# Zeroed rows and expert weights issued in pieces, tables made in the first attention, last base made ahead, in a transformer layer with experts

## The chip, the cores and the metric

One core of one Trainium2 chip. The metric is the device time of one execution in microseconds; a kernel's time is the median of its runs. Before the change it is 676.67 us (three runs, 676.24 to 677.87).

## What is computed

Sixteen batches of 256 tokens with 128 features, all in float32. From `c`, each batch gets six modulation rows. Cut to what matters:

```python
mod = (silu(c) @ wmod).reshape(16, 6, 1, 128)            # sa, ca, ga, sb, cb, gb; |ga|, |gb| kept >= 0.25
h = layernorm(x) * (1 + ca) + sa
x = x + ga * attention_1(h, W, b)                        # one head of 128, causal
h = layernorm(x) * (1 + cb) + sb
h2 = h + attention_2(rmsnorm(h, g1), wq, wk, wv, wo)     # 16 query heads, 4 key heads of 64, rotary, causal
x = x + gb * (h2 + moe(rmsnorm(h2, g2)))
# moe: the top 2 of 8 experts by a softmax of two logits. An expert keeps its first 512 places, counted over all
# 4096 tokens; a token goes through one expert m (the larger of those that kept it):
# y = gelu(xf @ w2[m] * (xf @ w1[m])) @ w3[m], and each of its two slots is y, or xf itself where that slot was dropped
```

## The kernel before

**The loop.** A body handles pieces of several batches at once, so that engines overlap: the first attention (`a_` items) runs two batches ahead, the projections of the second one (`f_`) one batch ahead, the second attention (`q_`) at the batch itself, its tail with router and places (`t_`) one behind, the sending of rows (`s_`) two behind. Each engine has its order of items written out by hand (`PE_ORDER`, `DVE_ORDER`, `ACT_ORDER`, `POOL_ORDER`, `SP_ORDER`, read by `work`; a `<` or `>` behind an item moves it by one batch). Engines execute in that order and wait on semaphores. TensorE's results other than scores go through a ring of four PSUM banks; `ring_uses` numbers the uses in TensorE's order, and use m goes to bank m % 4 and waits until use m - 4 has been emptied.

**The start.** SP issues all loads on one queue (L481 to L516): `c`, identity, x of batch 0, constants, the first attention's weights, x of batches 1 and 2 (`x_in` has `XIN` = 3 buffers), five loads for the second attention (`g1`, `wk`, `wv`, the rotary tables, `wq`), the modulation rows out to DRAM and back, `wo`, and 24 loads of expert weights (three for each of 8 experts, 128 KB each). Then two gates (L519), and part 0 of the zeros (L524). In the loop, `d_load` waits for `h2` of the batch three before (L535) and loads x and the modulation rows; behind the loads of batch 3 goes part 1 of the zeros, behind those of batch 4 parts 2 and 3.

**The zeros.** `expert_rows` in DRAM has 1024 rows of 388 floats for each of 8 experts. Tokens are scattered into it by GpSimd (`s_send`, L1034), two indirect DMAs a batch; the rest of a block of 128 rows must be zero, so the whole of it is zeroed in `ZERO_PARTS` = 4 parts (each a quarter of every expert's rows). Before the first scatter GpSimd waits for all four parts (L1030). Batches up to n fill at most the first n + 1 parts of an expert.

**The tables.** Once, at `f_xrT` of batch 0: ScalarE (`part_halves`, L828 to L842) copies the rotary tables and `wq`, `wk` so that the halves of heads lie apart, six copies; TensorE transposes six blocks (`rope_tables`, L624) into two ring uses `f_tab`; ScalarE copies them to `rope` (L930, L933). VectorE uses `rope` first in `f_k` of batch 0.

**The tail of a batch.** VectorE's `t_score` (L1311 to L1317) ends with `drop_score`. GpSimd's `t_base` (L1016 to L1026) then makes base = (xf * drop_score + h) * gate + base_all in four operations, and `s_send` waits for the base and for the scatter's index (`t_row`, L1320 to L1329). A row carries its base, its gate and its score to the experts. After the last batch VectorE makes the table of blocks (L1123 to L1138, ready at `s_tab`), and the places of what lies outside (L1140 to L1147).

**The blocks.** 39 blocks of 128 rows, each of one expert: SP waits for the table and the scatters (L570 to L572), then for each block reads its first row number into a register (L575) and loads it (L576); TensorE transposes it (L789), multiplies by the expert's `w1` and `w2` (L796), ScalarE and VectorE make the product and Gelu (L968), TensorE multiplies by `w3` (L804), VectorE adds the base, GpSimd scatters the rows to the output (L1045). Gelu is in another table of ScalarE's than the exponential.

**SP's queue in the loop.** `q_d` stores the reciprocals of a softmax's sums to DRAM (L552), `q_w` loads them back spread over partitions (L562, two loads each, four `q_w` a batch) and VectorE multiplies by them (L1183, L1187); `d_store` writes the batch's base rows to the output (L566).

## Time and profile before

| | us |
|---|---|
| time, median of three runs | 676.67 |
| the profiled execution's own time | 678.8 |
| its span | 677.0 |
| TensorE busy (5741 matmuls) | 602.0, 89% |
| VectorE busy | 516.5, 76% |
| ScalarE busy | 480.9, 71% |
| GpSimd busy | 288.6, 43% |
| DMA | 61.20 MB, 90 GB/s over the span |
| share of TensorE in the chain that ended last | 77% |

The page cuts the span into 40 slices of 16.9 us: TensorE's busy tenths are 4 6 2 8 7 at the start, then 9 up to the 33rd slice, then 8 3 2 9 9 9 9 3; DMA's are 5 8 9 9 0 at the start. The start, until the loop runs full, takes some 90 us; the last batch's tail and the table lie between 557 and 601 us, and the blocks come behind. A row of the timeline gives start, duration, engine and line, what was written from what, and in brackets how long the engine had been idle before it and what ended that. PEclk is TensorE's granted clock, 1.00 for 2.4 GHz and 0.50 for 1.2 GHz. SPq is SP's queue of DMA issues.

### The profile page before, as it was taken

To read this page: it belongs to the slowest core of one execution; us is meant where nothing else is said; L and a number is where in the kernel's file an instruction comes from. 1 tells how busy PE (TensorE), PEld (TensorE's weight loads), DVE (VectorE), ACT (ScalarE), POOL (GpSimd) and SP (SyncE) were. 2 spreads that over 40 slices of the span, in tenths; PEclk is the share of its full clock that TensorE was granted. 3 is DMA by queue.
4 is the path that set the end of the run, shared out by engine and by line. 5 is a ranking of instruction groups with operands and counts; after the bars stand their busy time and mean duration, and the time that the engine had idled before them with its cause. 6 is when DMAs were issued, how large, how long until landed. Compare 5 with 4: busy or idle time off the path is not lost.

```text
span 677.0 us, 18365 instructions
## 1 busy us (share of the span) xinstructions
PE 602.0 (89%) x5741; PEld 490.7 (72%) x5741; DVE 516.5 (76%) x1662; ACT 480.9 (71%) x1808; POOL 288.6 (43%) x428
## 2 busy tenths in 40 slices
PE   4628799999999999999999999999999998329993
PEld 2526677887878787978787878878777875329993
DVE  3428477798989888989898888989888753557883
ACT  1335598798989888888888888988887873006551
POOL 1215142344445454536373635444463511324774
PEclk9769799999999999999999999999999996759997
DMA  5899020203040303131221213030302213136720
GB/s 178 261 390 376 26 66 21 76 18 107 11 114 10 115 15 110 28 98 41 85 70 54 77 48 95 16 93 9 89 27 74 64 42 86 29 98 194 215 83 4
DMA packets 72382, 61.20 MB, mean 90 GB/s; under 512 B 6950, under 2 KB 66034, under 8 KB 72288
## 3 DMA queue, kind: packets, MB, share of 16 engines
q1 hardware_dynamic: 68992, 52.79, 26.4%
q0 software_dynamic: 3296, 7.25, 2.9%
q8 instruction: 48, 0.79, 0.5%
q14 instruction: 46, 0.38, 0.2%
HBM read 37.66 MB, written 24.02 MB: 91 GB/s over the span
## 4 chain that ended last, share of the span: by engine, by line
PE 77%; DVE 7%; ACT 7%; issue 4%; POOL 2%; DMA 1%; SPq 1%; POOLq 0%; ACTq 0%; DVEq 0%
PE scores L646 13%; PE ring L689 12%; PE ring L669 11%; PE ring L614 9%; PE ring L740 6%; PE scores L796 5%; ACT probs L856 4%; PE ring L804 3%; PE ring L699 2%; PE scores L640 2%; PE ring L730 2%; PE ring L711 2%; PE ring L751 1%; PE ring L716 1%; PE ring L675 1%
## 5 line engine op out<-in xcount | busy, mean ns | idle before, releaser
L856 ACT ACTIVATE probs<-scores,negmax 128x128 f32<-128x128 f32 (+1 forms) x512 | 210.0, 448 | 10.1 <-DVE negmax L1160 8.8
L1160 DVE TENSOR_REDUCE negmax<-scores 128x2 f32<-128x512 f32 (+1 forms) x192 | 124.7, 679 | 45.1 <-PE scores L646 45.1
L875 ACT COPY probsT<-ring 128x512 f32<-128x512 f32 x192 | 111.0, 602 | 17.0 <-PE ring L669 16.4
L856 ACT ACTIVATION_READ_ACCUMULATOR probs<-scores,negmax 128x1 f32 x512 | 119.3, 233 | 0.0
L669 PE MATMUL ring<-ident,probs 128*128 128x128 f32 x768 | 110.4, 278 | 3.3 <-ACT probs L856 2.8
L1008 POOL TENSOR_TENSOR qT<-turned 128x256 f32<-128x256 f32 x128 | 91.4, 734 | 47.8 <-DVE turned L1247 47.8
L646 PE MATMUL scores<-kT,qT 32*128 32x128 f32 (+1 forms) x2048 | 100.0, 339 | 1.9 <-ACT scores L868 1.9
L669 PEld LDWEIGHTS ring<-ident,probs 128*128 128x128 f32 x768 | 91.8, 145 | 10.6 <-issue 4.7
L646 PEld LDWEIGHTS scores<-kT,qT 32*128 32x128 f32 x2048 | 81.8, 191 | 23.7 <-issue 19.2
L689 PE MATMUL ring<-probsT,vtok 128*64 128x256 f32 (+1 forms) x640 | 95.4, 437 | 0.0
L614 PE MATMUL ring<-xrT,wqkv_sb 128*128 128x256 f32 x320 | 84.0, 387 | 0.0
L1008 POOL TENSOR_TENSOR kT<-turned 128x256 f32<-128x256 f32 x32 | 22.7, 730 | 132.2 <-DVE turned L1247 132.2
L689 PEld LDWEIGHTS ring<-probsT,vtok 128*64 128x64 f32 x640 | 42.4, 139 | 32.4 <-issue 8.5
L740 PE MATMUL ring<-wo_sb,attnT 128*128 128x128 f32 x512 | 62.4, 275 | 0.0
L740 PEld LDWEIGHTS ring<-wo_sb,attnT 128*128 128x128 f32 x512 | 60.7, 192 | 0.7
L614 PEld LDWEIGHTS ring<-xrT,wqkv_sb 128*128 128x128 f32 x320 | 56.5, 192 | 6.3 <-issue 1.1
L1246 DVE TENSOR_TENSOR turned<-ring,rope 128x512 f32<-128x512 f32 x80 | 54.4, 680 | 7.5 <-PE ring L614 7.5
L1247 DVE TENSOR_TENSOR turned<-ring,rope 128x512 f32<-128x512 f32 x80 | 54.5, 681 | 0.0
L1045 POOL DMA_INDIRECT out_dram<-qT,result_row x39 | 40.0, 1026 | 32.4 <-DVE result_row L1359 18.3
L796 PE MATMUL scores<-qT,probs 128*128 128x128 f32 x312 | 43.2, 283 | 0.0
L1016 POOL TENSOR_TENSOR base_tmp<-xf,drop_score 128x256 f32<-128x256 f32 x16 | 9.8, 612 | 77.8 <-DVE drop_score L1317 77.8
L796 PEld LDWEIGHTS scores<-qT,probs 128*128 128x128 f32 x312 | 39.9, 200 | 0.0
(201 smaller groups left out, 1069.5 us busy)
## 6 DMA issues: line engine op xcount, KB each, us to landing
spread<-reciprocals_of_sums SPq DMA_DIRECT2D x128, 128.0 KB, 3.3
expert_rows<-zeros SPq DMA_DIRECT2D x4, 3104.0 KB, 16.8
h<-expert_rows SPq DMA_DIRECT2D x20, 194.0 KB, 2.7
base_all<-expert_rows SPq DMA_DIRECT2D x19, 194.0 KB, 2.7
mod_in<-modulation_rows SPq DMA_DIRECT2D x16, 192.0 KB, 3.4
w_sb<-in_L_ffn_w SPq DMA_DIRECT2D x24, 128.0 KB, 2.9
x_in<-in_L_attn_x SPq DMA_DIRECT2D x16, 128.0 KB, 3.0
xf<-modulation_rows SPq DMA_DIRECT2D x16, 128.0 KB, 5.5
```

The lines of the kernel that those rows point to most:

```text
L614: last = mm(bank[:, m * T:(m + 1) * T], wqkv_sb[:, columns + m * P:columns + (m + 1) * P], xrT[:, :], start=True, stop=True)
L646: last = mm(scores[kv][:, m * nk:(m + 1) * nk], qT[k][rows, g, a, i * P:(i + 1) * P], kT[k][rows, a, 0:nk], start=False, stop=a == 1, skip ...
L669: last = tr(bank[:, at:at + P], probs[p][:, kv, first:first + P], ident[:, :])
L689: last = mm(bank[K * m:K * m + K, at:at + width], vtok[k][:, kt, kv, :], probsT[p][:, kv, kt * width:(kt + 1) * width], start=kt == 0, sto ...
L740: last = mm(bank[:, i * D:(i + 1) * D], attnT[k][:, ch, i * P:(i + 1) * P], wo_sb[:, ch, :], start=ch == 0, stop=ch == NCH - 1)
L796: last = mm(scores[j % DEEP][:, m * P:(m + 1) * P], we[j % WBUFS][:, m * P:(m + 1) * P], xbT[j % 2], start=True, stop=True)
L856: last = nc.scalar.activation(probs[p][:, kv, m * nk:(m + 1) * nk], scores[kv][:, m * nk:(m + 1) * nk], ACT.Exp, bias=negmax[p][:, kv, m:m ...
L875: emptied(nc.scalar.copy(probsT[unit(u, n)[1]][:, kv, :], bank_of(f"q_T{u}{kv}", n)[:, :]), f"q_T{u}{kv}", n)
L1008: last = nc.gpsimd.tensor_tensor(dst[:, a, :], by_cos[:, a, :], by_sin[:, 1 - a, :], ALU.add)
L1160: v.tensor_reduce(negmax[p][:, kv, 0:len(groups)], scores[kv][:, :].rearrange("p (g t) -> p g t", g=len(groups)), AX_X, ALU.max, negate=Tr ...
L1246: tt(by_cos[:, :, :], both, rope[:, 0:1, :].to_broadcast([P, 2, T]), ALU.mult)
L1247: emptied(tt(by_sin[:, :, :], both, rope[:, 1:3, :], ALU.mult), item, n)
```

## The change

- SP: the loads of x for batches 1 and 2 go behind the second attention's five loads. Part 0 of the zeros is issued right behind `wo`, ahead of the gates. Parts 1 to 3 are each cut into four pieces of two experts, and a piece is issued behind each `q_w` of batches 0 to 2. The three loads of expert e's weights are issued behind `d_store` of batch e.
- GpSimd waits for part n before it sends batch n.
- The halves are parted by ScalarE ahead of `a_qk` of batch 0, and the tables are made at `a_ta` of batch 0 (TensorE ahead of its transposes, ScalarE ahead of its copy); the two ring uses move with them.
- The last batch's base: GpSimd makes h * gate, xf * gate and base_all + h * gate without `drop_score`; VectorE adds drop_score * (xf * gate) behind `drop_score`.
- ScalarE executes a Gelu on one column behind its last item of the loop.
- SP reads block 0's row number before it waits for the scatters.

```diff
@@ -134,7 +134,7 @@
     for item, n in work(PE_ORDER):
         if item[0:3] != "q_S" and item != "t_wo0":
             uses.append((item, n))
-    first = uses.index(("f_xrT", 0))
+    first = uses.index(("a_ta", 0))
     uses = uses[2:first] + uses[0:2] + uses[first:]
     for m, use in enumerate(uses):
         at[use] = m
@@ -406,7 +406,7 @@
         s_yp = sem("y_product")
         s_yb = sem("yb_ready")
         s_ys = [sem(f"y_stored{k}") for k in range(YBUFS)]
-        s_zeroed = sem("tables_zeroed")
+        s_zeroed = [sem(f"rows_zeroed{k}") for k in range(ZERO_PARTS)]
         s_zeros = sem("zeros_ready")
         s_xfzero = sem("rest_of_rows_zeroed")
         s_place = sem("result_row_ready")
@@ -490,13 +490,13 @@
                          allow_slow_non_contiguous=True).then_inc(s_wa, 16)
             sp.dma_start(bv_bc[:, :], bias[2 * D:3 * D].rearrange("(a d) -> a d", a=1).to_broadcast([P, D])
                          ).then_inc(s_wa, 16)
-            for n in range(1, XIN):
-                load_x(n)
             sp.dma_start(g1_col[:, :], g1.rearrange("(p a) -> p a", a=1)).then_inc(s_wf, 16)
             sp.dma_start(wqk_loaded[:, HQ:HQ + HKV, :], wk.rearrange("c (h d) -> c h d", h=HKV)).then_inc(s_wf, 16)
             sp.dma_start(wqkv_sb[:, (HQ + HKV) * K:], wv).then_inc(s_wf, 16)
             sp.dma_start(rope_loaded, k_rope).then_inc(s_wf, 16)
             sp.dma_start(wqk_loaded[:, 0:HQ, :], wq.rearrange("c (h d) -> c h d", h=HQ)).then_inc(s_wf, 16)
+            for n in range(1, XIN):
+                load_x(n)
             sp.wait_ge(s_setup_dve, SETUP_MOD)
             sp.dma_start(mod_dram, mod_rows[:, :, :].rearrange("b j d -> b (j d)")).then_inc(s_modout, 16)
@@ -510,7 +510,7 @@
             sp.dma_start(wo_sb[:, :, :], wo.rearrange("(c p) d -> p c d", p=P)).then_inc(s_wt, 16)
-            for e in range(E):
+            def load_expert(e):
                 sp.dma_start(w12_sb[:, e, 0:HID], w1[e]).then_inc(s_moew, 16)
                 sp.dma_start(w12_sb[:, e, HID:], w2[e]).then_inc(s_moew, 16)
                 sp.dma_start(w3_sb[:, e, :, :], w3[e].rearrange("(c p) d -> p c d", p=P)).then_inc(s_moew, 16)
@@ -519,27 +519,23 @@
                 sp.dma_start(xf[n % 2][:, :, R_GATE:R_GATE + D], mod_dram[n:n + 1, GB * D:].unsqueeze(0)
                              .to_broadcast([P, NT, D])).then_inc(s_gate[n % 2], 16)
-            def zero_part(n):
-
-                sp.dma_start(xs_dram.rearrange("(e n p r) d -> p n e (r d)", e=E, n=ZERO_PARTS, p=P)[:, n, :, :],
-                             zeros[:, :].unsqueeze(1).to_broadcast([P, E, ROWS // ZERO_PARTS // P * ROW])
-                             ).then_inc(s_zeroed, 16)
-
+            def zero_part(n, first, count):
+
+                sp.dma_start(xs_dram.rearrange("(e n p r) d -> p n e (r d)", e=E, n=ZERO_PARTS, p=P)
+                             [:, n, first:first + count, :],
+                             zeros[:, :].unsqueeze(1).to_broadcast([P, count, ROWS // ZERO_PARTS // P * ROW])
+                             ).then_inc(s_zeroed[n], 16)
+
+            sp.wait_ge(s_zeros, 1)
+            zero_part(0, 0, E)
             sp.wait_ge(s_xfzero, 1)
             for n in range(2):
                 load_gate(n)
-            sp.wait_ge(s_zeros, 1)
-            zero_part(0)
             for item, n in work(SP_ORDER):
                 if item == "d_load" and n >= XIN:
                     sp.wait_ge(s_h2, n - XIN + 1)
                     load_x(n)
                     load_mod(n)
-                    if n == XIN:
-                        zero_part(1)
-                    elif n == XIN + 1:
-                        zero_part(2)
-                        zero_part(3)
                 elif item == "d_gate" and n >= 2:
                     sp.wait_ge(s_scat[n % 2], 16 * NT * (n // 2))
@@ -561,18 +557,25 @@
                         src = rden_dram[number, first + m:first + 8:2, :].unsqueeze(0).to_broadcast([K, 4, P])
                         sp.dma_start(spread[SPREADS.index(part)][m * K:(m + 1) * K, :].rearrange("p (c t) -> p c t", t=P),
                                      src).then_inc(s_spread[SPREADS.index(part)], 16)
+
+                    piece = 4 * n + SPREADS.index(part)
+                    if piece < 4 * (ZERO_PARTS - 1):
+                        zero_part(1 + piece // 4, E // 4 * (piece % 4), E // 4)
                 elif item == "d_store":
                     sp.wait_ge(s_base, n + 1)
                     sp.dma_start(out[n, :, :].rearrange("(i p) d -> p i d", p=P), xf[n % 2][:, :, R_BASE:R_BASE + D]
                                  ).then_inc(s_based[n % 2], 16)
+                    if n < E:
+                        load_expert(n)
             sp.wait_ge(s_tab, 1)
+            first = sp.value_load(blk_row[0:1, 0:1], min_val=0, max_val=DUMP - P)
             for k in range(2):
                 sp.wait_ge(s_scat[k], 16 * NBATCH // 2 * NT)
             for j in range(NBLK):
                 wait(sp, s_yb, j + 1 - XBUFS)
-                r = sp.value_load(blk_row[0:1, j:j + 1], min_val=0, max_val=DUMP - P)
+                r = first if j == 0 else sp.value_load(blk_row[0:1, j:j + 1], min_val=0, max_val=DUMP - P)
                 sp.dma_start(xb[j % XBUFS], xs_dram[bass.ds(r, P), :]).then_inc(s_xb[j % XBUFS], 16)
             for k in range(YBUFS):
                 sp.wait_ge(s_ys[k], 16 * len(range(k, NBLK, YBUFS)))
@@ -647,10 +650,12 @@
                                           kT[k][rows, a, 0:nk], start=False, stop=a == 1, skip_group_check=True)
                     last.then_inc(s_scores, 1)
                     continue
+                if item == "a_ta" and n == 0:
+                    pe.wait_ge(s_halves, 3)
+                    rope_tables()
                 if item == "f_xrT" and n == 0:
                     pe.wait_ge(s_wf, LOADED_F)
                     pe.wait_ge(s_halves, 6)
-                    rope_tables()
                 if item == "t_wo1" and n == 0:
                     pe.wait_ge(s_wt, LOADED_T)
                 if item != "t_wo0":
@@ -889,6 +894,8 @@
                     emptied(nc.scalar.activation(hT[:, :], bank_of(item, n)[:, 0:T], ACT.Identity,
                                                  bias=modT[:, 0, n:n + 1], scale=modT[:, 1, n:n + 1]), item, n)
                 elif item == "a_qk":
+                    if n == 0:
+                        part_halves()
                     made(act, "a_sa", n - 1)
                     made(act, item, n)
                     for j in range(2):
@@ -906,6 +913,12 @@
                                                     accum_out=sumA[:, i:i + 1])
                     emptied(last, "a_sa", n)
                 elif item == "a_ta":
+                    if n == 0:
+                        made(act, "f_tab", 0)
+                        emptied(nc.scalar.copy(rope[:, 1:3, :].rearrange("p a t -> p (a t)"), bank_of("f_tab", 0)[:, :]),
+                                "f_tab", 0)
+                        made(act, "f_tab", 1)
+                        emptied(nc.scalar.copy(rope[:, 0, :], bank_of("f_tab", 1)[:, 0:T]), "f_tab", 1)
                     made(act, "a_pva", n - 1)
                     made(act, item, n)
                     emptied(nc.scalar.copy(probsAT[:, :], bank_of(item, n)[:, 0:3 * P]), item, n)
@@ -924,13 +937,6 @@
                                                     scale=rms2[:, i:i + 1])
                     last.then_inc(s_xr, 1)
                 elif item == "f_xrT":
-                    if n == 0:
-                        part_halves()
-                        made(act, "f_tab", 0)
-                        emptied(nc.scalar.copy(rope[:, 1:3, :].rearrange("p a t -> p (a t)"), bank_of("f_tab", 0)[:, :]),
-                                "f_tab", 0)
-                        made(act, "f_tab", 1)
-                        emptied(nc.scalar.copy(rope[:, 0, :], bank_of("f_tab", 1)[:, 0:T]), "f_tab", 1)
                     for last in PROJECTED + ("f_v",):
                         made(act, last, n - 1)
                     made(act, item, n)
@@ -959,6 +965,9 @@
                     nc.scalar.activation(gap_exp[:, :], gap[:, :], ACT.Exp).then_inc(s_gexp, 1)
+
+            act.wait_ge(s_scored, NBATCH - 1)
+            nc.scalar.activation(squares3[:, 0, 0:1], squares3[:, 0, 0:1], ACT.Gelu)
             act.wait_ge(s_tab, 1)
             for t in range(NBLK + 3):
                 if 0 <= t - 3 < NBLK:
@@ -1009,6 +1018,16 @@
                     last.then_inc(s_roped, 1)
                 elif item == "t_rms":
                     rsqrt(n, rms3[:, :], ms3_eps[:, :], ms3[:, :], 1.0 / D, 1e-6, s_ms3, s_ms3eps, s_rms3)
+                elif item == "t_base" and n == NBATCH - 1:
+
+                    pool.wait_ge(s_gate[k], 16 * (n // 2 + 1))
+                    pool.wait_ge(s_xf, n + 1)
+                    gate = xf[k][:, :, R_GATE:R_GATE + D]
+                    base = xf[k][:, :, R_BASE:R_BASE + D]
+                    nc.gpsimd.tensor_tensor(base, h[:, :, :], gate, ALU.mult).then_inc(s_pbase, 1)
+                    nc.gpsimd.tensor_tensor(base_tmp[:, :, :], xf[k][:, :, 0:D], gate, ALU.mult).then_inc(s_pbase, 1)
+                    pool.wait_ge(s_pbase, 3 * n + 2)
+                    nc.gpsimd.tensor_tensor(base, base_all[:, 2 * n:2 * n + 2, :], base, ALU.add).then_inc(s_pbase, 1)
                 elif item == "t_base":
                     pool.wait_ge(s_gate[k], 16 * (n // 2 + 1))
@@ -1026,8 +1045,9 @@
                     nc.gpsimd.tensor_tensor(xf[k][:, :, R_BASE:R_BASE + D], base_all[:, 2 * n:2 * n + 2, :],
                                             base_tmp[:, :, :], ALU.add).then_inc(s_base, 1)
                 elif item == "s_send":
-                    if n == 0:
-                        pool.wait_ge(s_zeroed, 16 * ZERO_PARTS)
+                    if n < ZERO_PARTS:
+
+                        pool.wait_ge(s_zeroed[n], 16 if n == 0 else 16 * 4)
                     pool.wait_ge(s_sidx, n + 1)
                     pool.wait_ge(s_base, n + 1)
                     for i in range(NT):
@@ -1314,7 +1334,17 @@
                     link(tt(kept_score[:, :, :], kept_any[:, :, :], score[:, :, :], ALU.mult))
                     v.tensor_reduce(xf[k][:, :, R_SCORE], kept_score[:, :, :], AX_X, ALU.add)
                     link(tt(score[:, :, :], score[:, :, :], kept_score[:, :, :], ALU.subtract))
-                    v.tensor_reduce(drop_score[:, :], score[:, :, :], AX_X, ALU.add).then_inc(s_scored, 1)
+                    last = v.tensor_reduce(drop_score[:, :], score[:, :, :], AX_X, ALU.add)
+                    if n < NBATCH - 1:
+                        last.then_inc(s_scored, 1)
+                    else:
+
+                        link(last)
+                        dve.wait_ge(s_pbase, 3 * NBATCH)
+                        for i in range(NT):
+                            last = stt(xf[k][:, i, R_BASE:R_BASE + D], base_tmp[:, i, :], drop_score[:, i:i + 1],
+                                       xf[k][:, i, R_BASE:R_BASE + D], ALU.mult, ALU.add)
+                        last.then_inc(s_base, 1)
                 elif item == "t_rank":
                     made(dve, item, n)
                     emptied(tt(rank_of[:, :, :], bank_of(item, n)[:, 0:NT * E].rearrange("p (i e) -> p i e", i=NT),
```

## Rows read from the trace of the kernel before

**Rows 1.** The windows: us, busy PE, PEld, DVE, ACT, POOL; PEclk, DMA
```profile
40.00:50.00 10.00, 1.12 (x6) 1.15 (x7) 3.05 (x13) 3.17 (x10) 0.88 (x2) 0.50 1.04 393
...
300.00:400.00 100.00, 100.00 (x1051) 80.51 (x1053) 89.40 (x285) 86.35 (x326) 49.08 (x76) 1.00 0.22 64
```

**Rows 2.** The timeline of the start: start us, us, engine, line
```profile
29.98 0.47 SPq L524 DMA_DIRECT2D expert_rows<-zeros  x1
...
30.49 0.58 SPq L474 DMA_DIRECT2D x_in<-in_L_attn_x  x1
...
36.47 0.65 PE L711 MATMUL ring<-qkA 128*128 128x256 f32 x2
44.02 0.48 DVE L1077 BATCH_NORM_STATS2 stats<-x_in 128x6 f32<-128x128 f32 x2 [7.69 <-DMA x_in<-in_L_attn_x]
...
50.62 0.84 PE L716 MATMUL ring<-ident,probsA 128*128 128x128 f32 x3
```

**Rows 3.** The page's DMA issues: count, KB each, median us to landing
```profile
expert_rows<-zeros SPq DMA_DIRECT2D x4, 3104.0 KB, 16.8
...
x_in<-in_L_attn_x SPq DMA_DIRECT2D x16, 128.0 KB, 3.0
xf<-modulation_rows SPq DMA_DIRECT2D x16, 128.0 KB, 5.5
```

**Rows 4.** The windows around the halves and the tables
```profile
46.40:48.80 2.40, 0.00 (x0) 0.00 (x0) 0.78 (x3) 2.38 (x8) 0.00 (x0) 0.50 1.03 395
48.85:50.88 2.03, 2.00 (x10) 2.03 (x11) 0.00 (x0) 0.88 (x3) 0.00 (x0) 0.50 1.06 383
```

**Rows 5.** The timeline of the first attentions of batches 0 and 1
```profile
16.78 0.84 ACT L895 ACTIVATE qkA<-ring,qk_bias 128x256 f32<-128x256 f32 x2 [2.16 <-PE ring L699]
...
21.37 0.52 PE L716 MATMUL ring<-ident,probsA 128*128 128x128 f32 x3 [1.96 <-ACT probsA L903]
...
21.92 0.48 ACT L911 COPY probsAT<-ring 128x384 f32<-128x384 f32 x1 [0.70 <-PE ring L716]
...
24.27 0.61 DVE L1214 SCALAR_TENSOR_TENSOR attA<-ring,rsumA,mod_in 128x128 f32<-128x128 f32 x2 [2.85 <-PE ring L722]
...
30.03 0.87 PE L716 MATMUL ring<-ident,probsA 128*128 128x128 f32 x3 [2.04 <-ACT probsA L903]
```

**Rows 6.** The timeline of batch 0's spreads, SP and VectorE
```profile
95.11 4.11 SPq L562 DMA_DIRECT2D spread<-reciprocals_of_sums  x6
...
109.63 0.69 DVE L1187 TENSOR_TENSOR attnT<-ring,spread 128x512 f32<-128x512 f32 x1 [0.60 <-PE ring L689]
```

**Rows 7.** Who waited for the spreads (us, times), whole span
```profile
  DVE attnT L1183: 4.7, 1
```

**Rows 8.** The timeline of the end
```profile
582.13 0.47 SPq L519 DMA_DIRECT2D xf<-modulation_rows  x1
...
594.56 0.72 POOL L1026 TENSOR_TENSOR xf<-base_all,base_tmp 128x256 f32<-128x256 f32 x1
...
598.26 0.19 DVE L1138 SCALAR_TENSOR_TENSOR blk_row<-turned 128x39 int32<-128x39 f32 x1
...
600.92 10.32 SPq L576 DMA_DIRECT2D h<-expert_rows  x10
...
609.58 1.28 ACT L968 ACT_TABLE_LOAD   x1
...
611.43 0.71 PE L804 MATMUL ring<-w_sb,attnT 128*128 x4 [0.99 <-ACT attnT L968]
```

**Rows 9.** The chain that ended last, near 600 us
```profile
599.96 0.47 SPq L575
```

**Rows 10.** The timeline behind the last drop_score, GpSimd and VectorE
```profile
592.96 0.72 POOL L1020 TENSOR_TENSOR base_tmp<-base_tmp,h 128x256 f32<-128x256 f32 x1
...
593.02 0.68 DVE L1327 SCALAR_TENSOR_TENSOR row<-expert,rank 128x2 f32<-128x2 f32 x1
```

**Rows 11.** L1327's sixteen: ns min/median/max, first and last start
```profile
L1327 DVE SCALAR_TENSOR_TENSOR row<-expert,rank x16: 160/160/683, 155.6 to 593.0; 128x2 f32<-128x2 f32 x16
```

## The prediction, made before the changed kernel ran

> **What bounds the kernel now.** Read the windows first. In the middle of the span TensorE is busy 100.00 of 100 us at full clock; from 40 to 50 us it is busy 1.12 of 10, while the DMA engines are busy all the time at 393 GB/s [rows 1]. The steady loop is bound by TensorE, which this change gives no less work there. What can be won lies at the two ends.
>
> The timeline of the start says what is late. SP issues the first part of the zeros at 29.98 and the load of x for batch 3 at 30.49, behind it. VectorE waits 7.69 us for that x, until 44.02. It executes in order, so the maxima of batch 2's first attention wait too, then ScalarE's exponentials, then TensorE: it ends the scores at 37.12 (36.47 + 0.65) and takes up the transposes of those probabilities only at 50.62 [rows 2]. A part of the zeros is 3104 KB [rows 3]; at 393 GB/s that is 7.9 us of all DMA engines. Between 44.02 and 50.62 there also lie ScalarE's copies that part the halves of heads (2.38 us) and the making of the tables (2.0 us, TensorE and ScalarE) [rows 4].
>
> **The start.** Part 0 of the zeros takes the queue place that the 24 expert loads had, near 17 us. Its 7.9 us of transfer end near 26, or, by the parts' median time to landing of 16.8 us, near 34 [rows 3]. The load of x for batch 3 still waits for h2 of batch 0, so it is issued near 30.6, and stands behind next to nothing; a load of x lands in 3.0 us [rows 3]. VectorE asks for it at 36.3 (44.02 less 7.69): the wait goes. Parts 1 to 3 now come in the loop, so the x of batch 4, which stood behind part 1, is free too. The loads of x for batches 1 and 2 move behind five weight loads on SP's queue; what covers them is the whole first attention of batch 0. If that were gone, they would cost at most their 3.0 us.
>
> The halves move in front of ScalarE's copy of the first q and k. ScalarE was idle for 2.16 us there; 2.38 us of work go in, so the copy is 0.2 us late, 0.3 with a gap. The six table transposes go to TensorE in front of L716, where it was idle for 1.96 us; with the transposes behind them they were 2.0 us of TensorE even at a clock of 0.50 (1.2 GHz), so they are hidden. The two table copies (0.88 us) stand in front of the copy at 21.92, where ScalarE was idle for 0.70: 0.2 us more [rows 4, 5]. The ring's turns shift by two places between the first and the third attention; following each use to the one four places before it, I find every bank emptied before it is wanted: 0. Together the start is 0.5 us late when the stall begins, at 37.6.
>
> From there, the batch before shows the step: from its scores to these transposes TensorE waited 2.04 us [rows 5]. The same again, and they start at 39.7 instead of 50.62: **10.9 us** won. The statistics of batch 3 lie beside TensorE's scores, as they did for the batches before. Behind it is the same program, so the loop moves ahead by as much. What is late next is the chain of scores, maxima and exponentials itself, which is why 10.9 of the 13.5 us go and no more.
>
> The clock is the unknown here: it was 0.50 from 40 us to 50.88 at least [rows 1, 4]. If the shorter pause leaves it at full, a stretch of work like the 2.0 us at 48.85 takes half: 1.0 us won. If it stays at half for one such stretch longer than before, 1.0 us is lost. I take 0, since the row that is nearest is the same step of the same program, and keep both ends.
>
> **The loop.** Twelve pieces of 776 KB (2.0 us of the DMA engines each at 393 GB/s) go behind the spreads of batches 0 to 2, and eight times three expert loads (384 KB, 1.0 us, three issues on SP) in front of the next store of reciprocals. Behind a piece stand the next spread and that store. In batch 0 the last six spread loads are issued from 95.11 to 99.2; with two pieces and the store in between, the last lands near 106, and VectorE multiplies by it at 109.63 [rows 6]: hidden, 3.6 us to spare. Over the whole span VectorE waited for one spread only, 4.7 us [rows 7], and that was in the drain, where no piece goes. Cost 0; its bounds are 0 and twelve times a piece's own 2.0 us, 24. GpSimd's wait for zeros moves from one for all before the first scatter to one for each part, a batch ahead: 0.
>
> **The end.** Before, drop_score released four GpSimd operations (the last ends at 595.28; four of 0.72 and their gaps take it back to 592.1), then the scatters, and SP's first load of expert rows went out at 600.92 [rows 8]. After, three GpSimd operations run ahead, once the gate is there: its load is issued at 582.13 and takes 5.5 us [rows 3, 8], so they run from 587.7 to about 590. VectorE puts one wait and two products of 128x128 (0.61 us, by such a pair in L1214 [rows 5]) behind drop_score: the base is ready at 592.8. Six small operations, 0.2 us a step, follow to the scatter's index: 594.0. This now releases the scatter, instead of 595.28: 1.3 us won. The table of blocks was ready at 598.45; it follows the index, which loses its holds by GpSimd (below), so near 597.8. SP used to read the first row number behind the scatter (from 599.96 [rows 9] to 600.92, 1.0 us); now it does so while the scatter lands. So its first load goes out near 598.8: 2.1 us won.
>
> Against it stands what the GpSimd operations cost VectorE at their new place. L1327 takes 0.16 us, but 0.68 at 593.02 [rows 11], ending with GpSimd's operation of 592.96 [rows 10]. From 587.7 to 590 VectorE is on the critical chain, from logits to mask, mostly with operations so small. Laid over each other, the second and the third GpSimd operation hold that chain 0.6 us in all. Bounds: 0, if the gate comes while VectorE waits for others, and 2.2 (3 x 0.72). So 1.5 us are left.
> The Trainium skill, page "SBUF — State Buffer", section "Who interferes with whom", has a rule that speaks against this move: a VectorE instruction with two inputs in SBUF and a GpSimd one that reads SBUF exclude each other for the whole instruction, and the later one fully blocks. The trace agrees, in the row of L1327. By that rule at its full price, three whole operations, the time would be 664.8 instead of 663.2.
>
> Last, Gelu's table: it was loaded (1.28 us) when the first block's product was there, and TensorE waited 0.99 us for it in front of L804 [rows 8]. The early Gelu on one column puts the load near 588, where ScalarE has nothing left to do: 1.0 us won. From there the blocks run at TensorE's pace, as before. The end: **2.5 us**.
>
> **Sum.** The profiled execution took 678.8 us, with a span of 677.0. Span after: 677.0 - 10.9 - 2.5 = 663.6; its time 665.4. The median of the runs shown, 676.67, is 2.1 below that execution; the forecast is 676.67 - 13.4, 663.2 rounded down.
>
> **Rivals.**
> 1. The clock takes part back: TensorE runs at half clock one stretch longer at two places of the new start. Price 2 x 1.0: 665.2. For it: the clock was low in this stage already. Against: VectorE and ScalarE work beside it and would hide part. Chance 0.12. The other way round, with the tables filling TensorE's pause of 1.96 us and the long pause gone: 661.2; 0.12.
> 2. The change doesn't do what it says: x of batch 3 is still late, because the zeros in front of it need half again their 16.8 us. Then x lands near 42 and 5 of the 7.69 us stay: 668. Against: they took 16.8 us when four parts were in the queue together. 0.05.
> 3. Slower than before: the pieces in the loop. The place is SP's DMA queue behind each spread. If a piece holds the next spread and store longer than the 3.6 us to spare, VectorE waits, the attention's output is late, and TensorE, which has no idle time in the loop, stops with it. It decides from 1.1 us a piece (12 x 1.1 = 13.2); at 2.0 each the time is 687. Against: nobody waited for a spread in the loop, and 2.0 fits into 3.6. 0.03.
> 4. Something at the start that I took for hidden becomes the bound (the projections and rotation that follow) and keeps half of the 10.9 us: 668.7. 0.06.
>
> **Numbers.** The forecast itself has 0.62. The range, 660 to 668, reaches below to the better clock (661.2) with no hold of VectorE (0.6 less) and the runs' own spread, above to the worse clock, the holds at full price (1.6 more) and rival 2. It leaves out rivals 3 and 4. This measurement can tell 0.3%, 2.0 us, from no change: faster 0.95, same 0.02, slower 0.03, since only rival 3 ends above 676.67 and a mild form of it near it.
>
> **What would show it.** In the changed profile: VectorE's statistics of batch 3 without a wait for DMA; TensorE's pause at 37 us some 2 us long; L832 near 14.6 and L624 near 19.7; DMA quiet near 28; no wait for a spread between 85 and 160; L614's first projection 11 us earlier. At the end the three GpSimd operations stand before the last drop_score and the two products behind it, Gelu's table is loaded before the blocks, and from the last L751 to SP's first load of rows it is 1.5 us less. Wrong would be: a new wait of TensorE between 40 and 90 us, a clock of 0.50 there for longer than before, less than all of TensorE busy from 90 to 160, or an end phase that is no shorter.

## The result and the profile after

The changed kernel takes **659.6 us** (median of four runs, 659.04 to 659.86), the kernel before 677.25 on the same chip: a ratio of 0.974, 95% interval 0.9723 to 0.9757. That is 17.6 us won where 13.4 were forecast. The profiled execution took 659.47 us with a span of 657.7; beside the span of before, 677.0, that is 19.3 us, of which 1.8 will turn out to move from run to run: one pair of profiled executions is not a measure to 2 us.

The windows of the changed kernel (us; busy PE, PEld, DVE, ACT, POOL with their counts; PEclk, DMA share, GB/s), to be read beside [rows 1]:

```profile
20.00:40.00 20.00, 13.71 (x65) 10.44 (x65) 12.00 (x49) 9.61 (x34) 4.41 (x10) 0.86 0.60 210
40.00:54.00 14.00, 10.95 (x81) 8.73 (x81) 13.26 (x34) 7.51 (x27) 9.51 (x16) 0.96 0.02 5
54.00:100.00 46.00, 41.19 (x418) 32.14 (x417) 28.84 (x66) 35.79 (x132) 12.96 (x21) 0.93 0.34 108
100.00:540.00 440.00, 437.26 (x4483) 353.27 (x4482) 381.26 (x1205) 375.35 (x1435) 204.16 (x314) 1.00 0.27 82
```

Where before had 393 GB/s and an idle TensorE, from 40 us on, there are now 5 GB/s and a TensorE busy for 10.95 of 14 us. The start in the timeline (start, duration, engine, line, output from input, idle time before and what ended it), beside [rows 2, 5]:

```profile
14.52 1.00 ACT L837 COPY attnT<-probsT 128x256 f32<-128x256 f32 x3
...
16.79 0.84 ACT L902 ACTIVATE qkA<-ring,qk_bias 128x256 f32<-128x256 f32 x2
16.96 0.58 SPq L524 DMA_DIRECT2D expert_rows<-zeros  x1
...
19.36 1.49 PE L627 MATMUL ring<-ident,attnT 128*128 128x128 f32 x6
...
21.53 0.53 PE L721 MATMUL ring<-ident,probsA 128*128 128x128 f32 x3 [0.68 <-ACT probsA L910]
...
28.64 0.52 PE L721 MATMUL ring<-ident,probsA 128*128 128x128 f32 x3 [2.04 <-ACT probsA L910]
...
34.20 0.48 DVE L1097 BATCH_NORM_STATS2 stats<-x_in 128x6 f32<-128x128 f32 x2
34.55 0.65 PE L716 MATMUL ring<-qkA 128*128 128x256 f32 x2
...
37.24 0.52 PE L721 MATMUL ring<-ident,probsA 128*128 128x128 f32 x3 [1.82 <-ACT probsA L910]
...
37.61 2.26 PE L617 MATMUL ring<-xrT,wqkv_sb 128*128 128x256 f32 x5
```

The statistics of batch 3 (34.20) wait for nothing; the row of before waited 7.69 us for x [rows 2]. The halves (14.52) fit into ScalarE's idle time: its copy of the first q and k is at 16.79, where it was at 16.78 [rows 5]. The tables (19.36) take TensorE 1.49 us of its idle 1.96. The transposes of batch 2 start at 37.24 instead of 50.62.

The zeros in the page's DMA issues (count, KB each, median us to landing), beside [rows 3]:

```profile
expert_rows<-zeros SPq DMA_DIRECT2D x12, 776.0 KB, 5.7
...
expert_rows<-zeros SPq DMA_DIRECT2D x1, 3104.0 KB, 12.9
...
x_in<-in_L_attn_x SPq DMA_DIRECT2D x16, 128.0 KB, 3.4
```

Part 0 landed 12.9 us after its issue at 16.96, near 30. Of the spreads' tile, what their users sat idle for is this, beside [rows 7]. No wait for a spread is left in the loop, and none in this record. The 4.7 us of before lay between h of batch 14 and h of batch 15 (567.27 us), where no piece goes, and are no gain of the change: the changed kernel's two later records have such a wait there too, of 4.25 and 4.21 us.

```profile
its engine sat idle before it (us, times) until:
  PE ring L694: 17.0, 31
```

The timeline of the end, beside [rows 8]:

```profile
565.30 0.42 DVE L1271 TENSOR_TENSOR h<-ring,h 128x256 f32<-128x256 f32 x1 [3.11 <-POOL xf L1045]
...
570.68 0.17 DVE L1286 TENSOR_TENSOR logits<-ring,rb_bc 128x16 f32<-128x16 f32 x1 [2.36 <-PE ring L756]
570.83 0.72 POOL L1027 TENSOR_TENSOR xf<-h,xf 128x256 f32<-128x256 f32 x1 [0.63 <-DMA xf<-modulation_rows]
...
571.16 0.40 DVE L1294 TENSOR_TENSOR gap<-top 128x2 f32<-128x2 f32 x1
...
571.51 0.72 POOL L1028 TENSOR_TENSOR base_tmp<-xf 128x256 f32<-128x256 f32 x1
...
571.88 1.28 ACT L970 ACT_TABLE_LOAD   x1
571.88 0.37 DVE L1298 CAST idxf<-idx 128x4 f32<-128x4 uint32 x1
...
572.31 0.76 POOL L1030 TENSOR_TENSOR xf<-base_all,xf 128x256 f32<-128x256 f32 x1
572.51 0.58 DVE L1303 CAST picked_bf<-picked 128x16 bf16<-128x16 f32 x1
...
576.42 0.16 DVE L1337 TENSOR_REDUCE drop_score<-score 128x2 f32<-128x4 f32 x1
576.62 0.61 DVE L1345 SCALAR_TENSOR_TENSOR xf<-base_tmp,drop_score,xf 128x128 f32<-128x128 f32 x2
...
583.28 9.22 SPq L579 DMA_DIRECT2D h<-expert_rows  x9
...
587.21 1.91 PE L801 MATMUL scores<-qT,probs 128*128 128x128 f32 x8
...
592.08 0.71 PE L809 MATMUL ring<-w_sb,attnT 128*128 x4
```

Three GpSimd operations (570.83 to 573.07) run while VectorE is on the critical chain, and three of VectorE's small operations are held by them: 0.40, 0.37 and 0.58 us. Gelu's table is loaded at 571.88, and TensorE's first product with `w3` (592.08) waits for nothing.

**Where 19.3 us went**, as the lead over before at milestones of the two timelines. Each is the start of a row in each trace, the end of the scores its start and duration:

| milestone | before | after | lead | gained there |
|---|---|---|---|---|
| transposes, attention of batch 0 | 21.37 | 21.53 | -0.16 | -0.16 |
| the same, batch 1 | 30.03 | 28.64 | 1.39 | 1.55 |
| end of the scores of batch 2 | 37.12 | 35.20 | 1.92 | 0.53 |
| transposes, batch 2 | 50.62 | 37.24 | 13.38 | 11.46 |
| first projection (L614, now L617) | 51.48 | 37.61 | 13.87 | 0.49 |
| h of batch 0 (L1251, now L1271) | 121.51 | 107.34 | 14.17 | 0.30 |
| h of batch 14 | 558.14 | 543.97 | 14.17 | 0.00 |
| h of batch 15 | 581.69 | 565.30 | 16.39 | 2.22 |
| last logits | 587.08 | 570.68 | 16.40 | 0.01 |
| first load of expert rows | 600.92 | 583.28 | 17.64 | 1.24 |
| first product with `w3` | 611.43 | 592.08 | 19.35 | 1.71 |

### The profile page after: what moved, and what is told of

The parts are those of the page before. It is cut to its first block, busy times and chain, and to the rows that moved or that the text cites. A ratio compares the mean times of both kernels' runs of the same rounds, so it can differ in the third digit from the quotient of the medians.

```text
span 657.7 us, 18378 instructions
## 1 busy us (share of the span) xinstructions
PE 597.0 (91%) x5741; PEld 486.5 (74%) x5741; DVE 516.4 (79%) x1664; ACT 480.8 (73%) x1809; POOL 288.0 (44%) x427
## 4 chain that ended last, share of the span: by engine, by line
PE 78%; DVE 8%; ACT 8%; issue 3%; DMA 1%; POOL 1%; SPq 1%; POOLq 0%; ACTq 0%; DVEq 0%
PE scores L649 14%; PE ring L694 13%; PE ring L674 11%; PE ring L617 9%; PE ring L745 6%; PE scores L801 6%; ACT probs L861 4%; PE ring L809 3%; PE scores L643 2%; PE ring L735 2%; PE ring L704 2%; PE ring L716 2%; PE ring L756 1%; PE ring L721 1%; PE ring L680 1%
## 5 line engine op out<-in xcount | busy, mean ns | idle before, releaser
L674 PE MATMUL ring<-ident,probs 128*128 128x128 f32 x768 | 108.7, 275 | 3.2 <-ACT probs L861 2.9
L674 PEld LDWEIGHTS ring<-ident,probs 128*128 128x128 f32 x768 | 89.8, 143 | 10.6 <-issue 5.2
L617 PE MATMUL ring<-xrT,wqkv_sb 128*128 128x256 f32 x320 | 84.7, 390 | 0.0
L617 PEld LDWEIGHTS ring<-xrT,wqkv_sb 128*128 128x128 f32 x320 | 56.8, 193 | 6.2 <-issue 0.7
## 6 DMA issues: line engine op xcount, KB each, us to landing
expert_rows<-zeros SPq DMA_DIRECT2D x1, 3104.0 KB, 12.9
```

The lines of the kernel that those rows point to most:

```text
L617: last = mm(bank[:, m * T:(m + 1) * T], wqkv_sb[:, columns + m * P:columns + (m + 1) * P], xrT[:, :], start=True, stop=True)
L674: last = tr(bank[:, at:at + P], probs[p][:, kv, first:first + P], ident[:, :])
```

## The experiments

All times are medians; each ratio is to the kernel before on the same chip, whose medians there were 676.41, 676.96, 677.08, 675.90 and 677.33 us. Two theories stood over the surplus. One: the change keeps TensorE's clock up, at the start because the tables fill a pause. The other: part of it, above all that of the drain (from h of batch 14 to h of batch 15), only moves from run to run and is no work of the change.

**1. The tables late again, and late with a filler in their place.** The first kernel undoes the move of halves and tables alone; the second adds six transposes of the identity to it, in TensorE's idle time ahead of the transposes of batch 0, where the change puts the tables:

```diff
+ late_tables_filled:
                 elif item == "a_ta":
+                    if n == 0:
+                        for _ in range(6):
+                            tr(bank[:, 0:P], ident[:, :], ident[:, :])
                     taken(pe, "a_sa", n)
```

> The changed kernel with halves and tables made again at f_xrT of batch 0; everything else stays. Theory (TensorE's work in its pause at 19 us is what kept the clock at 1.00 from 22 to 31 us): the scores of batch 2 end at 37.1 again instead of 35.2, and the halves and tables stand in the chain behind the exponentials (4.1 us more): first projection about 6 us later than in the changed kernel, time 665 to 666. Rival (the clock there has nothing to do with the tables' place): scores of batch 2 end near 35.1, time 663.5.

> As late_tables, but TensorE executes six transposes of the identity in its pause ahead of the first a_ta, whose results are overwritten. Theory: the clock stays at 1.00 from 22 to 31 us, scores of batch 2 end near 35.2, time 2 us below late_tables (663 to 664). Rival: as late_tables within 0.3 us.

666.63 us (ratio 0.986, 0.9815 to 0.9906) and 665.27 (0.9853, 0.9808 to 0.9899). In total they don't differ beyond their intervals, so the 2 us that were expected between them are not shown; in their first 32 us they do. Windows of the tables late, then its row of batch 1:

```profile
20.00:32.00 12.00, 7.36 (x32) 5.76 (x33) 6.39 (x27) 4.63 (x18) 1.76 (x4) 0.76 0.89 302
```
```profile
30.01 0.88 PE L719 MATMUL ring<-ident,probsA 128*128 128x128 f32 x3 [2.04 <-ACT probsA L906]
```

The same two of the filled one:

```profile
20.00:32.00 12.00, 7.54 (x40) 5.95 (x40) 6.76 (x30) 5.13 (x18) 2.70 (x7) 0.88 0.93 320
```
```profile
28.39 0.52 PE L722 MATMUL ring<-ident,probsA 128*128 128x128 f32 x3 [2.04 <-ACT probsA L909]
```

Transposes whose result nobody uses bring batch 1 forward by 1.62 us: three transposes take 0.52 us instead of 0.88, and the granted clock of the stretch is 0.88 instead of 0.76. So it is the filling of the idle time, not the tables' being ready, that won the 1.55 us of the table above. Over all records of this study: with nothing in that pause the next four products (L702 here) took 1.91 us in 4 of 4, with tables or filler in it 1.03 us in 14 of 16; batch 1's transposes started at 30.0 to 30.8 us in the first, at 27.6 to 29.1 in the 14, at 30.1 and 30.4 in the two others. What the tables late cost beyond it shows in batch 2's transposes: 43.23 against 37.24. Of the 6.0 us between them 2.05 are there by the end of batch 2's scores (37.25 against 35.20, the 1.37 of batch 1 among them); the other 3.94 are the halves and tables back in the long pause behind the scores (5.98 us from one row to the other against 2.04), where 4.1 were expected.

**2. Either half alone.** SP's part (zeros with GpSimd's waits for them, x, expert weights, row number) on the kernel before, then the tables' move alone on it; the kernel before and the changed one beside them.

> The kernel before with SP's part of the change alone (part 0 of the zeros early, pieces, expert loads in the loop, SP's row number ahead; GpSimd's waits for zeros go with it). The wait for x of batch 3 is gone, halves and tables stay in the chain: transposes of batch 2 at 43.2 as in late_tables, end phase as before save for the row number. Time about 667.5 to 669. If the zeros were the whole gain: 660.

> The kernel before with halves and tables early alone. The 7.69 us wait for x stays, 4.1 us of copies and tables leave the chain behind it: transposes of batch 2 at 46.5, time 672.5; with the better clock at 22 to 31 hidden behind the stall, no more. If the two parts need each other: 676.

> The kernel before, unchanged, profiled once more, to see which stretches of half clock belong to the work and which move from run to run. If they belong to it: drain (last but one h to last) 23.5 us and first projection at 51.5 again. If they move: drain between 20.7 and 23.6.

> The changed kernel, unchanged, profiled once more and timed beside the parts. Drain 21.3 us and first projection at 37.6 again if the clock belongs to the work; if it moves, first projection between 37.3 and 40 (as in parts_behind_x4) and drain between 20.7 and 23.5. Time 659 to 662.

SP's part: 668.52 (0.9878, 0.9848 to 0.9909), 8.6 us won. The tables: 671.38 (0.9919, 0.9903 to 0.9936), 5.7 won, though x of batch 3 is as late as before. Both with the end's two changes: 659.20 (0.974, 0.9724 to 0.9757), 17.9. So 3.6 us lie in the end's other edits and in what the two parts give together. At the transposes of batch 2 SP's part brings 50.62 down to 43.56 (7.1 us, the wait for x), the tables' move to 46.09 (4.5 us), both to 37.24. SP's part was not split further: what the moved expert weights and the moved x of batches 1 and 2 give beside the zeros is not shown. The kernel before again: 676.71 (1.0007, 0.9986 to 1.0028).

Its trace settles the drain. The last two `h` of the second record of before, and its window there:

```profile
557.43 0.42 DVE L1251 TENSOR_TENSOR h<-ring,h 128x256 f32<-128x256 f32 x1 [2.72 <-PE ring L740]
...
579.18 0.42 DVE L1251 TENSOR_TENSOR h<-ring,h 128x256 f32<-128x256 f32 x1 [3.11 <-POOL xf L1026]
```
```profile
558.00:581.00 23.00, 16.30 (x109) 10.79 (x109) 9.52 (x50) 7.04 (x28) 6.22 (x10) 0.84 0.27 70
```

21.75 us from one to the other, where the first record of before has 23.55 with a granted clock of 0.79 from 558 to 582. The same program, 1.8 us apart. The changed kernel's three records have 21.33, 21.08 and 20.71. Over all 20 records the long drain comes three times: 23.55 here, 23.49 with pieces fourfold (experiment 4) and 23.21 with start filled (experiment 6), each at a granted clock of 0.78. The other 17 have 20.70 to 21.76 us, at 0.84 to 1.00. Two of the three long ones have the change, so it is not the change that makes the drain short.

**3. Work added in the loop,** to see whether the place at which the loop ends changes the drain: 16 or 24 transposes of the identity more in the attention of batch 8.

```diff
                 elif item == "a_ta":
+                    if n == 8:
+                        for _ in range(24):
+                            tr(bank[:, 0:P], ident[:, :], ident[:, :])
```

> The changed kernel with sixteen transposes of the identity (0.107 to 0.11 us each at full clock, 1.7 us in all) added to TensorE's work in batch 8's first attention; results overwritten. Theory (the 2.2 us that the drain gained come from the clock, which does not fall and rise at fixed points of the work, so that a later drain meets another stretch of half clock): the delay of the drain is 1.7 us, and the time is not 659.6 + 1.7 but moves by another 1 to 2 us one way or the other. Rival (the drain is shorter because of the change itself): 661.3 and the drain as long as in the changed kernel, 21.3 us from the last but one h to the last.

> As loop_plus_16 with twenty-four transposes, 2.6 us. Theory: drain between 21.3 and 23.6 us long, together with loop_plus_16 not the same length in all. Rival: 662.2 and a drain of 21.3 us.

661.95 (0.9788, 0.9762 to 0.9815) and 664.60 (0.9823, 0.9803 to 0.9842). From h of batch 0 to that of batch 14 there are 438.36 and 439.20 us, against 436.63: 1.73 and 2.57 more, 0.108 us for each transpose. Whatever TensorE gets in the loop costs its whole duration there. The drains, 21.32 and 20.84, lie where the others lie; shifting it by these amounts did nothing that can be told from the runs' own movement, and there the expected 1 to 2 us one way or the other did not come. What exactly moves it stays open. So does one thing more: the totals rose by more than the work, by the ratios some 3 and 5.6 us above the changed kernel (each within about 2), and the two profiled executions don't show where.

**4. The pieces.** All twelve behind the load of x of batch 4 at once; then, with the pieces where the change puts them, further zeros to a table that nobody reads behind each: as many again, and three times as many.

```diff
+ pieces_twice (pieces_fourfold: 6 experts' worth instead of 2)
                         zero_part(1 + piece // 4, E // 4 * (piece % 4), E // 4)
+                        sp.dma_start(more_dram.rearrange(...)[piece],
+                                     zeros[:, :].unsqueeze(1).to_broadcast([P, 2, ROWS // ZERO_PARTS // P * ROW])
+                                     ).then_inc(s_more, 16)
```

> The changed kernel with all twelve pieces behind the load of x for batch 4, none in the loop. If the pieces cost nothing in the loop (lead constant at 14.17 us over batches 0 to 14 says so): 659.6 within 0.5. If they cost something hidden in the lead: less than 659. If x of batch 5 or the first spreads are late behind 24 us of zeros: more.

> The changed kernel; behind each piece another 776 KB of zeros go to a table that nobody reads, so each is 1552 KB, about 4 us of all DMA engines: just over the 3.6 us to spare that I gave the spreads. By that: a wait of VectorE for a spread of 0.4 to a few us in some of batches 0 to 2, time 660 to 664. If the room is as large as 6 us: 659.6 to 660.5 and no wait for a spread.

> The changed kernel; behind each piece another 2328 KB of zeros are written to a table that nobody reads, so each piece is 3104 KB, about 8 us of all DMA engines. My slower rival says that 3.6 us is to spare behind a piece: then VectorE waits for spreads in batches 0 to 2 and the time rises by some us per batch, 5 to 20 us in all, with idle TensorE between 80 and 170 us. If the spreads have far more room than that: 659.6 to 661.

Behind x of batch 4: 660.82 (0.9755, 0.9728 to 0.9781), the changed kernel's time within the intervals. So it is the place behind the early loads of x that matters, and spreading the pieces over the loop is not needed for the time. (They were still twelve pieces of 776 KB; whole parts in that place were not run.) This is one of the two records in which batch 1 started late in spite of early tables, at 30.37. Twice: 664.05 (0.9805, 0.9767 to 0.9844), some 4 us more. Who waited for the spreads there:

```profile
  DMA spread<-reciprocals_of_sums: 6.6, 4
who waited for it (us, times):
  DVE attnT L1213: 6.6, 4
  PEld ring L680: 2.7, 6
```

And fourfold, 707.33 (1.0469, 1.0428 to 1.0509):

```profile
  DMA spread<-reciprocals_of_sums: 42.4, 6
who waited for it (us, times):
  DVE attnT L1213: 37.5, 3
  PEld ring L680: 35.5, 4
```

That is rival 3's mechanism, link by link: the spread is late behind the piece, VectorE waits for it, TensorE waits for VectorE. It sets in between 776 and 1552 KB a piece. At 1552 KB VectorE waits 6.6 us (1.2 of them in the drain, where no piece goes) and the stretch between h of batch 0 and of batch 14 grows by 1.6 (438.25 against 436.63), the longest of the waits (3.73 us, at 98.80) lying ahead of it; at 3104 KB 30.3 us are lost in that stretch alone (466.95).

**5. The end, one part undone at a time:** the last base by GpSimd behind `drop_score` as before; no early Gelu; the first row number read behind the wait for the scatters.

```diff
- act.wait_ge(s_scored, NBATCH - 1)
- nc.scalar.activation(squares3[:, 0, 0:1], squares3[:, 0, 0:1], ACT.Gelu)
  (no_early_gelu)
...
- first = sp.value_load(blk_row[0:1, 0:1], min_val=0, max_val=DUMP - P)
- r = first if j == 0 else sp.value_load(blk_row[0:1, j:j + 1], min_val=0, max_val=DUMP - P)
+ r = sp.value_load(blk_row[0:1, j:j + 1], min_val=0, max_val=DUMP - P)
  (row_number_late)
```

> The changed kernel with the last batch's base made as before, by GpSimd behind drop_score. My term: the base ahead and the row number together won 1.5 us; the trace says 1.24 from the last logits to SP's first load. So undoing the base alone costs 0.5 to 1.3 us: 660.1 to 660.9. Rival (the base won nothing, since the holds by GpSimd gave it back): 659.6.

> The changed kernel without the early Gelu on one column. My term: TensorE waits 1.0 us for the table load in front of the first w3 product, time 660.6. If more of the 1.7 us that the blocks' start gained hangs on it: up to 661.3. If ScalarE's load would have been hidden: 659.6.

> The changed kernel with SP reading block 0's row number behind the scatters again. My term: 1.0 us between the last scatter's landing and SP's first load, if the table isn't what it waits for: from last logits to first load 13.4 to 13.6 instead of 12.6. If the table is the later one, 12.6 to 12.9.

659.63 (0.9765, 0.9733 to 0.9797), 659.53 (0.9764, 0.9731 to 0.9796) and 660.15 (0.9768, 0.9752 to 0.9784). None of the totals differs from the changed kernel's beyond its interval: the 0.5 to 1.3 us expected of the base and the 1.0 of the Gelu don't show there, and only the stages tell something. From the last logits to the first load of rows the changed kernel has 12.60, 12.66 and 12.72 us in its three records; with the old base 13.02, with the row number late 13.49. So the base gives 0.4 and the row number 0.8. SP's part alone, with the row number early and the old base, has 13.02 as well, and the kernel before 13.84. The cost of the base's move stands in the same stage of the old base's trace, where VectorE's subtraction and casts run free:

```profile
570.49 0.16 DVE L1284 TENSOR_TENSOR gap<-top 128x2 f32<-128x2 f32 x1
...
570.97 0.17 DVE L1288 CAST idxf<-idx 128x4 f32<-128x4 uint32 x1
...
571.40 0.17 DVE L1293 CAST picked_bf<-picked 128x16 bf16<-128x16 f32 x1
...
574.91 0.16 DVE L1327 TENSOR_REDUCE drop_score<-score 128x2 f32<-128x4 f32 x1
```

They take 0.16, 0.17 and 0.17 us instead of 0.40, 0.37 and 0.58; `drop_score` comes 4.90 us behind the logits (570.01) instead of 5.74: the three GpSimd operations hold the chain for 0.84 us.

Without the early Gelu the table's load is back at 590.14 and TensorE waits 1.28 us in front of its first product with `w3`. But three kernels that keep the early Gelu wait there as well, 0.81 us (pieces behind x of batch 4), 0.86 (row number late) and 0.99 (pieces twice), for ScalarE's product. From the first product to the first with `w3` it is 4.87, 5.36 and 5.55 us in the changed kernel, 5.84 without the early Gelu, and 5.99, 6.27 and 6.08 in those three kernels that keep it. So its worth lies between nothing and some 1.0 us, and these records can't say it closer.

**6. Fillers wherever TensorE pauses.** If idle time costs clock, transposes of the identity in the changed kernel's own pauses should win more. They write a bank that the next product overwrites.

```diff
+FILL = {("a_ta", 1): 6, ("a_ta", 2): 6, ("f_xrT", 1): 10, ("q_T10", 0): 12}     # start_filled
+FILL = {..., ("q_R2", 15): 8}                                                   # start_drain_filled
...
+                for _ in range(FILL.get((item, n), 0)):
+                    tr(bank[:, 0:P], ident[:, :], ident[:, :])
```

The third, called all filled, has 32 more in front of the blocks.

> The changed kernel with transposes of the identity, results overwritten, in four more pauses of TensorE's start: six ahead of a_ta of batches 1 and 2, ten at f_xrT of batch 1, twelve ahead of the first transposes of the first pair of query groups. Theory (work in a pause keeps the clock at full): less time at 0.50 between 20 and 75 us than the changed kernel's 13.6, first h near 106 instead of 107.3 to 108.7, time 1 to 2 us lower. Rival (the fillers only lengthen the chain, or do nothing to the clock): equal or up to 2 us higher.

> As start_filled, with eight more transposes in the drain's pause of 2.1 us ahead of the last reciprocals' transpose. Theory: the drain takes 20.7 us or less every time, instead of 20.9 to 21.8. Rival: as start_filled.

> The changed kernel, unchanged, as the fillers' yardstick on this chip: 659 to 661, first projection between 37.3 and 40, drain between 20.7 and 23.5.

> start_drain_filled with thirty-two more transposes in TensorE's pause of 7.8 us ahead of the blocks (results overwritten), so that the blocks may start at full clock. If the blocks' start is bound by TensorE: the first three blocks' w1 and w2 products take 1.0 us each instead of 1.9, time 1 to 2 us below start_drain_filled. If it is bound by VectorE's wait for the fifth block of rows and by ScalarE (my reading of the trace): first w3 product at the same distance from SP's first load, 9.2 us or at most 0.5 less, time as start_drain_filled.

On one chip: the changed kernel 660.32 (0.9768, 0.9748 to 0.9788), start filled 656.82 (0.9721, 0.9696 to 0.9747), start and drain filled 655.91 (0.9696, 0.9679 to 0.9712). On another, all filled 655.53 (0.9683, 0.9652 to 0.9715). Windows of start filled:

```profile
20.00:32.00 12.00, 8.51 (x52) 6.63 (x51) 7.47 (x31) 5.84 (x20) 2.64 (x6) 1.00 0.94 329
32.00:100.00 68.00, 60.43 (x567) 48.05 (x566) 50.13 (x128) 50.75 (x190) 24.89 (x41) 0.97 0.24 80
```

The changed kernel of the same chip:

```profile
32.00:100.00 68.00, 57.99 (x511) 45.66 (x510) 46.14 (x118) 46.23 (x170) 24.20 (x40) 0.89 0.25 80
```

The granted clock from 32 to 100 us is 0.97 instead of 0.89, and h of batch 0 stands at 103.67 instead of 108.33 (105.16 and 102.89 in the two other filled kernels). 34 products without a use win 3.5 us (660.32 less 656.82); the two intervals just part. The drain's fillers add 0.9, which the intervals don't part, and with them the drain takes 20.97 and 21.17 us, where 20.7 or less was expected; without them it takes 20.70 to 21.76 in all but the long ones, so no gain in the drain is shown. The 32 in front of the blocks raised the clock there and won next to nothing, as all filled shows:

```profile
582.57 1.06 PE L807 MATMUL scores<-qT,probs 128*128 128x128 f32 x8
...
587.63 0.71 PE L815 MATMUL ring<-w_sb,attnT 128*128 x4 [1.60 <-ACT attnT L983]
```

The first products take 1.06 us instead of 1.91, and TensorE then waits 1.60 for ScalarE: from the first load of rows to the first product with `w3` it is 8.94 us, against 9.18 in start and drain filled. Start filled is the version whose gain is shown.

## Why the prediction was off

- **The start, 10.9 us: right in its mechanism.** The zeros stood in front of x, and from the end of the scores (35.20) to the transposes (37.24) it is 2.04 us, as forecast. Of the 11.5 us gained at that place the wait for x is some 7.1 by SP's part alone, the halves and tables 4 to 4.5 by the tables late and the tables' move alone. Of the 0.5 us that halves and tables were to be late 0.16 came, on the first transposes, as the halves fitted exactly.
- **The clock, taken as 0 with 1.0 us a stretch either way: this step failed.** "I take 0, since the row that is nearest is the same step of the same program" took the first attentions as they were before, though the change put work into TensorE's pause in front of them. Filling it gave 1.55 us by batch 1 and 0.53 more by the scores of batch 2, where rival 1's good side had counted a stretch of 1.0 there; a further 0.79 came between the long pause and h of batch 0 and wasn't traced to a stretch of its own. That rival had the direction right and its size, 2.0 us, too small for these records. 2.9 us against 0, and 0.3 from the lateness that didn't come, take 663.2 to 660.0; the end's surplus of 0.45 takes it to 659.6, just below the range. How large the term is moves too. From batch 0's transposes to batch 1's the kernel before has 8.66 and 9.02 us in its two records, the changed one 7.11, 7.11 and 7.10 in its three: 1.5 to 1.9 us are firm there. Behind it the second records give some back: their lead at h of batch 0 is 12.11 us instead of 14.17, and by the same sum as above their clock term is 1.4 instead of 2.9. Either is above the 0 of the forecast. Fillers gave another 3.5 us, so filling TensorE's pauses in the start was worth some 5 to 6 us in all, an estimate that adds the two.
- **The drain**, 2.2 us in these two records, was in no term. 1.8 of it is the record of before, whose execution stood 2.1 us above the median, so it is in the spans' difference (19.3) and not in the medians' (17.6; 17.9 and 15.6 in the two later timings of the unaltered pair). A range made from one profiled execution should have held such a movement.
- **The loop, 0: right.** The lead is 14.17 us at h of batch 0 and at h of batch 14. A spread lands 3.6 us after its issue, as median.
- **Rival 3 is real, but further off** than 2.0 us of transfer a piece: it needs between one and two times the size.
- **Rival 2** read the zeros' 16.8 us as those of four parts in the queue together. They were issued at 29.98, 32.71 and 47.65 us (the last two), and part 0 alone landed in 12.9.
- **The end, 2.5 us: 2.95 measured** (1.24 to the first load, 1.71 behind it), the sizes in part by luck. The 1.71 belong to this pair of records: from the first load to the first product with `w3` the changed kernel has 8.80, 9.39 and 9.50 us, the kernel before 10.51 and 10.06. The 1.0 us for Gelu's table is not shown by the experiment. The term for VectorE's holds was 0.6 by calculation and 0.84 by experiment. The second and third GpSimd operation were counted, and they held the two casts by 0.61 us together; the first was not, as the gate was expected 0.6 us behind the logits. It was there after 0.15, and the first operation held the subtraction in front of them by 0.24. The Trainium skill's page "SBUF — State Buffer", section "Who interferes with whom", says that copies and casts too can enter a mode that takes the port pair shared with GpSimd; the trace agrees, with the casts at 0.37 and 0.58 us instead of 0.17. Base and row number together gave 1.2 of the 1.5 us forecast.
- **"Faster" by far more than 0.3%**: so it was. Rivals 2 and 4 had nothing for them in the trace.

## What to carry to other kernels

Before looking at bytes, look at what stands in front of a small load on its queue: a large write that nobody needs yet cost 7 us from there (50.62 against 43.56 at the transposes of batch 2) and nothing behind. Of the 11 us won at that place the rest was work that stood in the same pause and fitted into earlier idle time. When a change moves small TensorE work, price the pause that it fills as well as the work itself: here six transposes in a pause of 1.96 us cost nothing, and the four products behind it took 1.03 us instead of 1.91. And compare two records of the same kernel before putting a stage's difference of 2 us down to a change.

## What the runs showed of the hardware

- The stretches at half clock move between executions of one program: the first projection of the changed kernel started at 37.61, 38.45 and 37.91, and the drain of before took 23.55 and 21.75 us. The Trainium skill's page "TensorE: Matmul & The Clock Gate", in its part on the clock gate, says that the clock follows how busy TensorE has been; the trace agrees in the main, with a granted clock of 0.76, 0.88 and 1.00 from 20 to 32 us where TensorE executed 32, 40 and 52 matmuls (tables late, late and filled, start filled).
- Three records don't follow. With the pieces behind x of batch 4 the tables were early, and batch 1's products ran at half clock all the same (granted 0.77 from 20 to 32 us, 36 matmuls); start and drain filled did the same (1.91 us). And in the second record of before the granted clock reads 0.95 there, with 30 matmuls, but the products themselves were slow; of before, second record:

```profile
24.71 1.91 PE L699 MATMUL ring<-hT,wa_sb 128*128 128x256 f32 x4
```

  and the same products of the changed kernel:

```profile
23.46 1.03 PE L704 MATMUL ring<-hT,wa_sb 128*128 128x256 f32 x4
```

  The same four matmuls, 1.91 and 1.03 us: the durations of a known form are the safer reading of the clock than the granted one.
- A write of 3104 KB landed in 12.9 us by itself (part 0 of the changed kernel), and in 16.8 as the median of the four of before [rows 3], of which two were issued one behind the other at 47.65.
